# The softmax sums of one head pair in four are inverted on 64 rows in PSUM

**Trace summary.** How to read it: one execution, slowest core, us unless ns; L and a number is a source line. 1 busy time by engine, 2 the same in 40 slices (tenths; PEclk the granted TensorE clock), 3 DMA queues, 4 the chain that set the end, 5 groups by cost and what they waited for, 6 DMA issues and landing times. The chain is left out here.

```text
span 1479.7 us, 22917 instructions
## 1 busy us (share of the span) xinstructions
PE 1417.1 (96%) x6661; PEld 1131.0 (76%) x6661; DVE 946.4 (64%) x1586; ACT 889.7 (60%) x1645; POOL 991.8 (67%) x865
## 2 busy tenths in 40 slices
PE   7999999999999999999999999999697999999998
PEld 5777787787778778778777777878465888888765
DVE  6766667676666767666676677665655555555455
ACT  3788678677867867886787687678522222222211
POOL 5688677678769768886976888688623755555340
PEclk8999999999999999999999999999899999999999
DMA  5112113112311311231131112116261222222191
GB/s 139 33 48 79 30 43 93 44 29 73 93 30 44 93 44 36 65 94 29 44 104 33 42 45 80 29 29 200 77 225 35 73 71 76 72 72 72 51 404 64
DMA packets 56452, 112.47 MB, mean 76 GB/s; under 512 B 19844, under 2 KB 25476, under 8 KB 56080
## 3 DMA queue, kind: packets, MB, share of 16 engines
q1 hardware_dynamic: 40048, 79.34, 18.1%
q0 software_dynamic: 8992, 18.96, 4.0%
q10 hardware_dynamic: 7296, 12.72, 2.6%
HBM read 60.60 MB, written 25.08 MB: 58 GB/s over the span
## 5 line engine op out<-in xcount | busy, mean ns | idle before, releaser
L543 POOL TENSOR_TENSOR p_lo<-probs,p_hi 128x512 fp32r<-128x512 f32 x512 | 660.5, 1307 | 215.9 <-ACT p_hi L721 212.8
L1062 DVE TENSOR_REDUCE mcol<-psMS 128x1 fp32r<-128x1024 f32 x256 | 313.0, 1223 | 135.0 <-PE psMS L1463 132.9
L719 ACT ACTIVATE probs<-bank 128x512 f32<-128x512 f32 x512 | 307.3, 600 | 128.5 <-PE bank L1491 115.2
L721 ACT ACTIVATE p_hi<-bank 128x512 fp32r<-128x512 f32 x512 | 305.9, 598 | 0.0
L1490 PE MATMUL bank<-q,k 128*128 128x512 f32 x512 | 213.3, 417 | 9.3 <-ACT p_hi L721 9.3
L1504 PE MATMUL bank<-p_hi,v_hi 128*128 128x512 f32 x512 | 202.6, 396 | 5.2 <-POOL p_lo L543 5.2
L1506 PE MATMUL bank<-p_lo,v_hi 128*128 128x512 f32 x512 | 202.4, 395 | 0.0
L1491 PE MATMUL bank<-q,k 128*128 128x512 f32 x512 | 202.4, 395 | 0.0
L1505 PE MATMUL bank<-p_hi,v_lo 128*128 128x512 f32 x512 | 200.9, 392 | 0.0
L1463 PE MATMUL psMS<-k,q 128*128 128x512 f32 (+1 forms) x512 | 160.9, 396 | 3.7 <-DVE mcol L1062 2.7
L872 ACT CAST xsT_hi<-bank 128x256 fp32r<-128x256 f32 x72 | 26.8, 372 | 203.4 <-PE bank L1672 203.4
(11 more groups left out here) (209 smaller groups left out, 2689.9 us busy)
## 6 DMA issues: line engine op xcount, KB each, us to landing
k<-k SPq DMA_DIRECT2D x64, 256.0 KB, 3.7
q<-q SPq DMA_DIRECT2D x64, 128.0 KB, 2.3
denp<-rden_dram SPq DMA_DIRECT2D x64, 128.0 KB, 2.9
w_raw<-y_dram SPq DMA_DIRECT2D x16, 512.0 KB, 14.8
xb<-in_x SPq DMA_DIRECT2D x8, 512.0 KB, 4.4
xn_dram<-xn SPq DMA_DIRECT2D x8, 512.0 KB, 3.7
xn2T_dram<-xn2T SPq DMA_DIRECT2D x8, 512.0 KB, 4.6
w_raw<-in_w1T ACTq DMA_DIRECT2D x8, 512.0 KB, 8.4
```

The lines of the kernel that those rows point to most:

```text
L543: nc.gpsimd.tensor_tensor(p_lo[:, n % NL, :], probs[:, n % NB, :], p_hi[:, n % NP, :].bitcast(F32), ALU.subtract).then_inc(p_lo_ok, 1)
L719: nc.scalar.activation(probs[:, n % NB, :], psS[n % 2], ACT.Exp, scale=SCALE).then_inc(exp_done, 1)
L721: nc.scalar.activation(p_hi[:, n % NP, :], psS[n % 2], ACT.Exp, scale=SCALE).then_inc(p_hi_ok, 1)
L1062: nc.vector.reduce_max(mcol[:, h % 2, t:t + 1], psMS[:], AX.X).then_inc(mx_done, 1)
```

**Timings so far.**

| | before |
|---|---|
| median of 3 runs | 1480.54 us (1477.55 to 1482.21) |
| the profiled execution's own time | 1481.47 us |
| its span | 1479.7 us |
| busy: TensorE, VectorE, ScalarE, GpSimd | 96%, 64%, 60%, 67% |
| copies of the sums (VectorE, line 1078) | 64, 688 ns each |
| VectorE's waits for the spread sums (line 1085) | 27.1 us in 24 |
| TensorE's waits for the normalized pairs (line 1477) | 9.3 us in 3, the longest 7.5 us |

**Task.**

```python
sim = jnp.einsum('bihd,bjhd->bhij', q, k) * SCALE
attn = jax.nn.softmax(sim, axis=-1)
out = jnp.einsum('bhij,bjhd->bihd', attn, v)
out = out.reshape(B, Nq, HEADS * DIM_HEAD)
return out @ Wo + bo
```

**Patch.** For the first three pairs nothing changes. For the fourth pair VectorE's copy of the sums becomes a reciprocal from the same 64 rows of PSUM to the same rows of `denp`; the transfers, the inversion of 128 rows by 8 and the waits for them are left out for that pair, the counts of the semaphores follow, and what waited for the transfers waits for the reciprocals (`norm_pair`, and ScalarE's queue before it loads the last weights).

```diff
             def spread_sums(b, p):
-                n = b * PAIRS + p
-                sp.wait_ge(den_sb, 2 * n + 2)
+                n = b * (PAIRS - 1) + p
+                sp.wait_ge(den_sb, b * HEADS + 2 * p + 2)
...
                 q_again(b, 1)
-                if b:
-                    spread_sums(b - 1, PAIRS - 1)
...
-            spread_sums(BATCH - 1, PAIRS - 1)
             xn2_store(BATCH - 1)
...
             def norm_pair(b, p):
-                pool.wait_ge(rden_in, 32 * (b * PAIRS + p + 1))
+                if p == PAIRS - 1:
+                    pool.wait_ge(den_sb, b * HEADS + HEADS)
+                else:
+                    pool.wait_ge(rden_in, 32 * (b * (PAIRS - 1) + p + 1))
...
-            act.wait_ge(rden_in, 32 * BATCH * PAIRS)
+            act.wait_ge(den_sb, BATCH * HEADS)
...
-                nc.vector.tensor_copy(denp[rows, :], psO[h % 2][sums_, :]).then_inc(den_sb, 1)
+                if p == PAIRS - 1:
+                    nc.vector.reciprocal(denp[rows, :], psO[h % 2][sums_, :]).then_inc(den_sb, 1)
+                else:
+                    nc.vector.tensor_copy(denp[rows, :], psO[h % 2][sums_, :]).then_inc(den_sb, 1)
...
             def sums(b, p):
-                n = b * PAIRS + p
+                n = b * (PAIRS - 1) + p
...
-                        if t == T_DEN[w > 0] and not (first and w == 0):
-                            sums(b if w else b - 1, (w - 1) % PAIRS)
+                        if t == T_DEN[1] and w > 0:
+                            sums(b, w - 1)
...
             sums_out(BATCH - 1, HEADS - 1)
-            sums(BATCH - 1, PAIRS - 1)
```

**Estimate beforehand.** TensorE was taken as the bound in the attention part (busy 96%), with VectorE handing it results just in time. 1480.5 + 31.5 of stalls - 7.3 of saved waits was given as 1504.7, rounded to 1504 us; range 1484 to 1526 us.

**After the run.** Slower: a run takes 3.2% more time than it did.

| | before | after |
|---|---|---|
| median | 1481.38 us (1477.55 to 1482.76) | 1531.05 us (1526.92 to 1532.54) |
| ratio after/before | | 1.0323, 95% interval 1.0300 to 1.0346 |
| span of the profiled execution | 1479.7 us | 1529.5 us |
| profiled: start of the reading of the last head's bank | 1055.2 us | 1106.3 us |

The kernel is slower by 3.2%. The loop over the elements is 51.1 us longer (1106.3 less 1055.2); behind it 1.3 us are won (1479.7 - 1055.2 = 424.5 us against 1529.5 - 1106.3 = 423.2).

A forecast was written before the change was run, and what follows sets the result against it.

The forecast's parts named there:

- The cost of the reciprocal: VectorE's 64x512 reciprocal, estimated from its small forms at 3.1 us, 2.4 us more than the copy it replaces.
- No slack at the next hand-over: VectorE's next results reach TensorE late: 2.4 us of stall at each seventh head, about 2.1 us at each eighth.
- the row of maxima: At the eighth head, VectorE's result that TensorE's scores need: 0.23 us of slack, so about 2.1 us of stall.
- waits saved in the loop: Inside the loop, TensorE's waits for the normalized pair go with the transfers: 1.8 us gained in all.
- the sum of the loop: Loss over the loop's elements, from stalls at seventh and eighth heads: 7 x 2.4 + 7 x 2.1 = 31.5 us.
- The gain at the end: Behind the last element, the output product's 7.48 us wait goes; 5.5 us counted, as VectorE still splits weights.
- The way to the other side: At 512 elements the reciprocal streams at about the copy's rate: no stall, about 1474 us; faster by over 0.3%: 0.11.

**Why the direction was right and the time was missed.**

The main cause of the measured 3.2% is the length of a single VectorE instruction in front of work that TensorE waits for (32.7 us more of idle TensorE in the loop), and TensorE's granted clock, which falls behind eleven of the fourteen stalls (18.4 us more of busy TensorE). With the reciprocals alone, put into the kernel before, the loop over the elements grew as much as with the whole change (1047.3 and 1046.3 us, against 995.2); with copies in their place the kernel took 1.0018 of the time before (0.9999 to 1.0037).

- **The cost of the reciprocal**, worked out from its small forms as 3.1 us, was near: 3.36 us, so 2.67 us more than the copy instead of 2.4. Between 128 and 512 elements a row it takes (3355 - 951) / 384 = 6.26 ns for each; the small forms had given 5.7.
- **No slack at the next hand-over**: right in kind. At the seventh head of an element, the first of the two whose sums are inverted, TensorE's waits for the low part of the values grew from 3.3 to 23.3 us over the seven elements. At the eighth it was not the row of maxima that the forecast named but the product for the maxima just ahead of it, which waits for VectorE to have read the one before: 0.9 us grew to 15.4. Together, less 1.9 us of waits for normalized pairs that went, that is 32.6 us; the forecast had 31.5 us of stalls, and 1.8 us of waits saved in the loop by leaving the transfers out. With the transfers kept and the reciprocals put in, those waits were down to 0.2 us as well, so that saving came in size, but the transfers are not shown to be its cause.
- **The step that failed is the sum of the loop**: it held the stalls alone. A term was missing, TensorE's clock. In the loop the granted clock was 1.00 before; in 6.6 us behind a stall it was 0.74, at eleven of fourteen places, and matmuls took 0.63 instead of 0.39 us. TensorE was busy for 18.4 us more with nearly the same matmuls (4321 in the trace instead of 4316). An estimate from the clock fits: 0.74 over 6.6 us is 1.7 us of full pace lost, and eleven times that is 18.9 us. With matmuls of no use run in the stalls, the clock of the loop was 1.00 and the kernel took 1.0157 of the time before instead of 1.0323: 18.7 us of loop come back in the profiled execution (24.6 us by the ratios), while the stalls stay.
- **The gain at the end was sized too high**: 5.5 us were forecast behind the last element, 1.3 us came. The wait of 7.5 us for the last normalized pair did go, but the second half of the output product then waited 5.0 us for VectorE, which was splitting weights. The forecast had seen that work in the way, but not how much: it hangs on ScalarE and not on the transfers, and began 9.4 us behind the reading of the last sums (8.5 before), so that it could not move forward with the pair.
- **The way to the other side**, a reciprocal that streams like a copy, was ruled out by its duration alone. With each reciprocal cut into four parts over four steps, VectorE worked more on them (60.5 us instead of 53.7), and the kernel took 1.0058 of the time before (1.0035 to 1.0080): what counts is how long the queue is kept in one piece, not what VectorE does in sum.

Put together for the profiled executions: 32.7 us of idle TensorE and 18.4 us of busy TensorE, less 1.3 us at the end, are the 49.8 us between the spans of 1479.7 and 1529.5 us. The range ended at 1526 us; the clock's term alone would have moved the forecast of 1504 us to 1522, the smaller gain at the end (4.2 us) to 1527, and 3.0 us more of stalls (32.7 less the 29.7 forecast, 31.5 - 1.8) to 1530. Two roundings of the forecast are off by 1 us and change nothing: its sum of 1504.7 is 1505, and with no stall its terms give 1473 us (1480.5 - 7.3) and not 1474.

The clock fell here from 2.4 GHz to its lower level of 1.2 GHz for a part of the 6.6 us behind waits of 3.58 and 2.29 us, on an engine that was busy for 95% of the loop (992.65 of 1046.30 us). Not each such wait was followed by a fall: behind two of six of 2.27 to 2.31 us the clock stayed at 1.00. The Trainium skill, "TensorE: Matmul & The Clock Gate", Part 1 on the clock gate, says that the array's clock is gated to half unless the engine has been busy of late; the trace agrees, with matmuls of 0.63 us behind eleven of the stalls and 0.39 us else. By that rule a possible term for the clock belongs beside each stall.

**What to carry to other kernels.**

Where an engine that feeds the limiting one works in order, look at the longest single instruction and at the first result behind it, not at the share of busy time: VectorE was busy 64% of the time, and 2.67 us more in one piece cost TensorE 2.9 us of standing at each seventh head and 2.1 us at each eighth ((23.3 - 3.3) / 7 and (15.4 - 0.9) / 7); in four parts over four steps the change lost 0.58% instead of 3.23%. Where the limiting engine is TensorE, a stall has a second price: read its granted clock behind the wait, and count what the lower level costs there as a term of its own. A round trip through memory that is waited for once is worth its wait only as far as the next engine in line is free: here a wait of 7.5 us went and 1.3 us were won.

**What the runs showed of the hardware.**

The reciprocal of VectorE is far from a copy's rate: 64x512 from PSUM takes 3355 ns and the copy 689, 64x128 takes 951 ns. The Trainium skill, "VectorE: DVE Perf Modes", in its walkthrough of the pipeline, describes it as an iterative divide with a repeat count of 8. At the 0.96 GHz that the page "Advanced Engine Details and Errata", Clock Domains, gives for VectorE, eight cycles for each element, if the count means one cycle each, would be an estimated 8.3 ns; the runs show 6.26 ns, and the measurement decides.

Work of no use can be a gain: 161 matmuls into a bank that is written over next, put where TensorE would have stood, brought the ratio from 1.0323 to 1.0157. The granted clock fell behind waits as short as 2.27 us, and behind others of 2.28 and 2.31 us it did not.
